# Queries and keys of cross attention split over two 64-row halves of the array, quantised residual rows taken less their mean, all engine orders rewritten

## The chip, the cores and the metric

One Trainium2 chip, eight cores. Each core runs the same program on four of the 32 batch rows; nothing passes between cores. The metric is device time in microseconds of the slowest core.

## The reference

```python
x = x + conv(_layernorm(x))                 # per channel: sum over past tokens of a complex decaying wave
x = x + xattn(_layernorm(x), ctx, ctx, mask)  # 16 heads of 8, softmax over 128 keys, mask -1e9
x = x + ffn(_layernorm(x))                  # silu(gate) * up, then down
# every linear of ffn: fp4_quant_dequant of activation and weight, blocks of 16:
#   scale = max(max|x|/6, 1e-12);  q = grid(|x|/scale) * sign(x) * scale
# shapes: x (32,128,128) f32, ctx (32,128,128), D = 128, F = 352
```

## The kernel before, in words

Batch rows are b = 0 to 3, each 128 tokens by 128 channels. Every engine has its order of steps written out by hand (L403 to L443 for GpSimd, L577 to L662 for ScalarE, L935 to L1111 for VectorE, L1313 to L1448 for TensorE, L271 to L304 for the DMA queue of SyncE); a step waits for semaphores and then issues its instructions, so a waiting step holds up all behind it on its engine.

**Front.** For each row: layernorm 1, a transpose (`turn_x`), a scan along tokens on VectorE (`turn_back`, `scan`, `turn_forward`), back into PSUM (`add_carry`, `add_conv`), a copy to X1 by ScalarE, layernorm 2, a transpose, and `project_q`. Keys and values come once for all rows (`project_k`, `project_v`).

**Parts.** Queries and keys go into the scores as bf16 parts whose sum is nearly fp32: first part, rest, second part, third part (`take_q`, `rest_q`, `second_q`, `third_q`; `keys`, `keys_rest`, `keys_second`, `third_k` on GpSimd). Six pairs of parts are stacked, so a head of 8 channels has 48 contraction rows. Channels lie on partitions and must come to those 48 rows for each head; SBUF to SBUF DMAs do it, six for the keys (`gather_k`, L253) and six for the queries of each of three groups of rows (`gather_q`, L259; two of the first group are issued by GpSimd, L335):

```python
sp.dma_start(KS[c * DK:(c + 1) * DK, :, :], KPARTS[:, part, :])
```

**Attention.** For a row and a group g of four heads, `scores` puts the mask bias (one 512-column matmul, L1209) and four matmuls of 48 rows (L1213) into bank g % 2; VectorE takes maxima over keys (L856). After four groups the 16 negated maxima are split in two bf16 parts, transposed (`turn_max`) and copied (`take_mT`). `scores_T` computes the same scores with keys on partitions into bank 2 + g % 2 (L1192, L1196), `less_max` (L1224) subtracts the maxima by a matmul of 32 rows, ScalarE takes the exponential (L528), and `weigh_v` multiplies with the values in four 32-column tiles at once (L1239). Then a transpose, division by the sums, a transpose, and `project_o` gives X2.

**FFN.** The weights are quantised during attention (GpSimd L358, ScalarE L560, VectorE L833 to L852), then turned (`turn_weights`). Each X2 goes through layernorm 3 (`norm3`), seven steps of `quantise_x`, `turn_xq`, `gate_up`, a Silu on ScalarE, `hidden`, `quantise_h` (its first and last products on GpSimd for rows 0 to 2), `turn_h` and `down`.

`keep_warm` (L1115) issues matmuls of zeros whose output nobody reads.

## Time and profile before

| | us |
|---|---|
| median of two runs | 109.91 (108.29 and 111.53) |
| the profiled execution, its own time | 107.79 |
| its span, slowest core (core 4) | 105.9 |
| its span, fastest core (core 0) | 95.0 |

The span runs from a core's first to its last instruction; the profiled execution's time is 1.9 us above the span of its slowest core. All numbers below are of this one execution.

### The profile page before, as it was taken

The numbers are of one execution on the slowest core, as the hardware profiler recorded it, in microseconds if no ns is written. First come the engines' busy times: TensorE is split into PE (matmuls) and PEld (weight loads), VectorE is DVE, ScalarE is ACT, GpSimd is POOL, SyncE is SP. The second block draws the span as 40 slices with busy tenths as digits, with TensorE's granted clock in tenths as the row PEclk, the third lists the DMA queues.
The fourth block names the chain that finished last, engine by engine and source line by source line (L and its number), as shares of the span: only waits on it lengthen the run. The fifth ranks groups of instructions, "written<-read, shape, count | busy, mean of one in ns | idle before, by whom it ended". The sixth has DMA issues, their size and how long they took to land.

```text
span 105.9 us, 1687 instructions; the slowest of 8 cores (95.0 to 105.9 us)
## 1 busy us (share of the span) xinstructions
PE 92.3 (87%) x602; PEld 51.3 (48%) x608; DVE 59.3 (56%) x188; ACT 40.7 (38%) x100; POOL 31.8 (30%) x48
## 2 busy tenths in 40 slices
PE   4918996797999859999999999999999989659990
PEld 1204784353444425455535574567566536236550
DVE  0995259998406898210440161847336999975710
ACT  5844661233400434222223302548678426143421
POOL 7625138486820699000000020002002225331000
PEclk9995579999999998555555556999999999999999
DMA  2795155557410013400000000000000000000100
GB/s 71 155 275 191 34 69 61 61 64 82 59 25 0 0 32 71 46 6 0 0 0 0 0 6 0 0 3 0 6 0 0 0 3 0 25 0 0 31 25 25
DMA packets 4648, 3.78 MB, mean 36 GB/s; under 512 B 1680, under 2 KB 4112, under 8 KB 4640
## 3 DMA queue, kind: packets, MB, share of 16 engines
q1 hardware_dynamic: 4576, 3.60, 18.6%
q8 instruction: 5, 0.08, 0.3%
q0 software_dynamic: 64, 0.07, 0.3%
q14 instruction: 3, 0.02, 0.1%
HBM read 1.83 MB, written 0.26 MB: 20 GB/s over the span
## 4 chain that ended last, share of the span: by engine, by line
PE 56%; DVE 25%; DMA 5%; ACT 4%; issue 4%; SPq 2%; POOL 1%
PE bank L1127 7%; PE bank L1213 7%; PE bank L1209 6%; PE bank L1224 6%; PE bank L1196 5%; DMA CTXT<-ctx_t 5%; PE bank L1192 5%; PE bank L1239 5%; PE bank L1167 2%; DVE HH L929 2%; DVE M L809 2%; PE bank L1171 2%; SPq L251 2%; PE bank L1258 1%; DVE q_h_norm L917 1%
## 5 line engine op out<-in xcount | busy, mean ns | idle before, releaser
L1127 PE MATMUL bank<-filler 128*128 128x512 bf16 x87 | 24.9, 407 | 1.7 <-POOL filler L310 1.4
L856 DVE TENSOR_REDUCE NM<-bank 128x4 f32<-128x512 f32 x16 | 10.9, 691 | 19.6 <-PE bank L1196 19.5
L315 POOL TENSOR_TENSOR RS<-VE,neg_half 128x1 f32<-128x1 f32 x12 | 7.4, 615 | 41.1 <-DVE VE L754 41.1
L528 ACT ACTIVATE PT<-bank 128x512 f32<-128x512 f32 x16 | 9.4, 597 | 13.3 <-PE bank L1224 13.2
L1127 PEld LDWEIGHTS bank<-filler 128*128 128x128 bf16 x93 | 9.8, 108 | 8.8 <-issue 2.1
L1213 PE MATMUL bank<-QS,KS 48*128 48x128 bf16 x64 | 8.0, 261 | 0.0
L1209 PE MATMUL bank<-IB,MB 128*128 128x512 bf16 x16 | 7.9, 493 | 0.1
L1192 PE MATMUL bank<-MB,IB 128*128 128x512 bf16 x16 | 7.5, 469 | 0.0
L1196 PE MATMUL bank<-KS,QS 48*128 48x128 bf16 x64 | 7.4, 248 | 0.0
L1224 PE MATMUL bank<-MT,SEL 32*128 32x128 bf16 x64 | 7.4, 249 | 0.0
L1213 PEld LDWEIGHTS bank<-QS,KS 48*128 48x128 bf16 x64 | 4.5, 111 | 5.8 <-issue 5.8
L1196 PEld LDWEIGHTS bank<-KS,QS 48*128 48x128 bf16 x64 | 4.2, 106 | 5.4 <-issue 5.4
L1239 PE MATMUL bank<-PT,VZ 128*32 128x128 f32 x128 | 6.3, 348 | 0.0
L1224 PEld LDWEIGHTS bank<-MT,SEL 32*128 32x128 bf16 x64 | 4.3, 105 | 2.7 <-issue 1.7
L1239 PEld LDWEIGHTS bank<-PT,VZ 128*32 128x32 f32 x128 | 4.2, 136 | 1.4 <-issue 1.3
L506 ACT ACTIVATE QPARTS<-bank,LATE_SB 128x128 bf16<-128x128 f32 x4 | 1.5, 368 | 8.6 <-PE bank L1162 8.6
L368 POOL TENSOR_TENSOR q_w_sum<-q_w_norm,q_w_magic 128x384 f32<-128x384 f32 (+1 forms) x3 | 2.7, 891 | 5.5 <-DVE q_w_magic L852 5.5
L388 POOL TENSOR_TENSOR HQ<-q_h_norm,q_h_minus_scale 128x352 f32<-128x352 f32 x3 | 2.4, 784 | 6.4 <-DVE q_h_norm L917 6.4
L778 DVE BATCH_NORM_STATS2 ST<-X 128x6 f32<-128x128 f32 x4 | 1.2, 290 | 5.5 <-ACT X L541 5.5
L1167 PE MATMUL bank<-CTXT,LATE_SB 128*128 128x512 f32 x2 | 2.0, 1126 | 2.4 <-DMA CTXT<-ctx_t 2.4
L383 POOL TENSOR_TENSOR q_h_norm<-HH,q_h_inv 128x352 f32<-128x352 f32 x3 | 2.4, 785 | 3.4 <-DVE q_h_inv L905 3.4
L1290 PE MATMUL bank<-WGU,XQT 128*128 128x352 f32 x8 | 3.2, 486 | 0.2 <-ACT XQT L545 0.2
(150 smaller groups left out, 170.5 us busy)
## 6 DMA issues: line engine op xcount, KB each, us to landing
KS<-KPARTS SPq DMA_DIRECT2D x6, 128.0 KB
WF<-wf SPq DMA_DIRECT2D x1, 560.0 KB, 7.3
QS<-QPARTS SPq DMA_DIRECT2D x6, 64.0 KB
LATE_SB<-late SPq DMA_DIRECT2D x1, 329.5 KB, 5.0
QS<-QPARTS SPq DMA_DIRECT2D x10, 32.0 KB
CTXT<-ctx_t SPq DMA_DIRECT2D x1, 256.0 KB, 5.6
MI<-mask SPq DMA_DIRECT2D x1, 256.0 KB, 6.0
y<-OUT SPq DMA_DIRECT2D x4, 64.0 KB, 1.5
```

Source lines behind the costliest of these rows:

```text
L315: pool.tensor_tensor(rs[b][:], ve[b][:], neg_half[:], ALU.pow).then_inc(rs_done, 1)
L528: act.activation(PT[b % 2][g][:], bank[2 + g % 2][:], ACT.Exp, scale=SCALE).then_inc(exp_done, 1)
L856: dve.tensor_reduce(NM[b][:, G * g:G * (g + 1)], bank[g % 2][:].rearrange("p (j k) -> p j k", j=G), AX_X, ALU.max).then_inc(max_done, 1)
L1127: pe.matmul(spare[:], filler[:, 0:P], filler[:], start=True, stop=True)
L1167: pe.matmul(k_ps, WT[:, 1, :], CTXT[:], start=True, stop=True).then_inc(k_done, 1)
L1192: pe.matmul(acc[:], IB[:], MB[:, row(b)].unsqueeze(1).broadcast_to([P, G, S]), start=True, stop=False, skip_group_check=True)
L1196: mm = pe.matmul(acc[:, j * S:(j + 1) * S], QS[0:KROWS, h, row(b)], KS[0:KROWS, h, row(b)], start=False, stop=(j == G - 1), skip_group_che ...
L1209: pe.matmul(acc[:], MB[:, row(b)], IB[:].unsqueeze(1).broadcast_to([P, G, S]), start=True, stop=False, skip_group_check=True)
L1213: pe.matmul(acc[:, j * S:(j + 1) * S], KS[0:KROWS, h, row(b)], QS[0:KROWS, h, row(b)], start=False, stop=False, skip_group_check=True)
L1224: mm = pe.matmul(acc[:, j * S:(j + 1) * S], SEL[:, h, :], MT[b][:], start=False, stop=(j == G - 1), skip_group_check=True)
L1239: mm = pe.matmul(pv_ps[32 * t:32 * (t + 1), r * S:(r + 1) * S], VZ[:, b, h, :], PT[b % 2][g][:, j * S:(j + 1) * S], start=(e == 0), stop=( ...
L1290: pe.matmul(gate_ps, XQT[b][:], WGU[:, 0, :], start=True, stop=True)
```

## The change

Heads are split in even and odd. Channels of q and k are reordered so that the even heads' channels lie on partitions 0 to 63 and the odd heads' on 64 to 127; a head has 64 contraction rows (six used of every eight, two zero), and matmuls for an even and an odd head alternate, each on its own half of the array and into its own bank. The second and third parts of q and k come from PSUM: TensorE subtracts each part with minus the identity, ScalarE reads what is left. Maxima are written into a tile of 128 columns that is transposed whole, and subtracted in 64-row tiles. Layernorm 3 gives only x less its mean to the quantiser (by ScalarE for rows 0 to 2), and 1/std goes into the scale. Silu becomes a Tanh and one more VectorE product. Masks come row by row; the last row's hidden part uses other PSUM banks; the last output is an addition on VectorE. The source issues 68 fillers instead of 93, and all orders change.

```diff
-            load(X[:, 0:1, :], x[:, 0:1, :], x_in[0])        # SyncE queue
-            load(X[:, 1:B, :], x[:, 1:B, :], x_in[1])
+            load(X[:, 1:2, :], x[:, 1:2, :], x_in[1])        # ahead of early
+            load(X[:, 2:B, :], x[:, 2:B, :], x_in[2])        # x of row 0: ScalarE queue, first_x
...
-                sp.dma_start(KS[c * DK:(c + 1) * DK, :, :], KPARTS[:, part, :]).then_inc(ks_in, 16)
+                sp.dma_start(KS[c:P:DK, :, :], KPARTS[:, part, :]).then_inc(ks_in, 16)
-                sp.dma_start(QS[c * DK:(c + 1) * DK, :, cols], QPARTS[:, part, cols]).then_inc(qs_in[n], 16)
+                sp.dma_start(QS[c:P:DK, :, cols], QPARTS[:, part, cols]).then_inc(qs_in[n], 16)
...
-            clear_v()
-            power1(0)
+            clear_q()                                        # memset of QS, 128x2048 f32; KS on VectorE, clear_k
+            clear_v(0)
+            clear_v(1)
+            power1(0)
...
+            def second_q(b):                                 # ScalarE; third_q the same with q_less 2b+2
+                act.wait_ge(q_less, 2 * b + 1)
+                act.activation(QPARTS[:, 1, row(b)], q_ps, ACT.Identity, bias=bq).then_inc(qp2_ready, 1)
...
-                act.activation(SG[b][:], gate_ps, ACT.Silu).then_inc(sg_ready, 1)
+                act.activation(SG[b][:], gate_ps[b], ACT.Tanh, scale=0.5).then_inc(sg_ready, 1)
+            def gated(b):                                    # VectorE, before hidden
+                dve.scalar_tensor_tensor(GG[b][:], SG[b][:], 1.0, gate_ps[b], ALU.add, ALU.mult).then_inc(gg_ready, 1)
...
-            def norm3(b):                                    # VectorE, waited for rs3 of GpSimd
+            def turned(b):                                   # ScalarE, rows 0 to 2; centred(3) on VectorE
+                act.activation(XC[b][:], X2[b][:], ACT.Identity, bias=MV3[b][:, 0:1], scale=-1.0)
+            def scale_x(b):                                  # waits for rs3, late in the chain
+                dve.tensor_scalar(q_x[b].minus_scale[:], q_x[b].max[:], RS3[b][:], ...
...
+            def last_out():
+                dve.tensor_tensor(OUT[B - 1][:], down_ps[B - 1], X2[B - 1][:], ALU.add).then_inc(last_out_ready, 1)
...
+            def less_q(b, part):                             # TensorE; less_k the same over 512 columns
+                pe.matmul(q_ps, minus_IB[:], QPARTS[:, part, row(b)], start=False, stop=True,
+                          skip_group_check=True).then_inc(q_less, 1)
...
+            def scores(b, r):
+                for e in range(2):
+                    if n >= 1:
+                        pe.wait_ge(max_done, 2 * n - 1 + e)
+                    pe.matmul(bank[e][:], IB[:], MB[:, row(b)].unsqueeze(1).broadcast_to([P, G, S]),
+                              start=True, stop=False, skip_group_check=True)
                 for j in range(G):
+                    for e in range(2):
+                        mm = pe.matmul(bank[e][:, j * S:(j + 1) * S], QS[half(e), G * r + j, row(b)],
+                                       KS[half(e), G * r + j, row(b)],
+                                       start=False, stop=(j == G - 1), skip_group_check=True)
...
+                        mm = pe.matmul(bank[2 + e][:, j * S:(j + 1) * S],      # less_max
+                                       SEL[half(e), l:l + 1].broadcast_to([TILE, S]), MT[b][half(e), :],
+                                       start=False, stop=(j == G - 1), skip_group_check=True)
...
-            keep_warm(10, 'start')
+            keep_warm(9, 'start')
             turn_x(0)
-            project_k()
+            keep_warm(8, 'start')
+            turn_x(1)
+            order_bias()
+            keep_warm(1, 'start')
+            project_k()
...
-            keep_warm(24, 'start')
-            scores(0, 0)
+            less_q(1, 1)
+            scores(0, 0)
```

## Rows read from the trace of the kernel before

**Rows 1.** The page: its first line, busy tenths in 40 slices, clock, DMA share.
```profile
span 105.9 us, 1687 instructions; the slowest of 8 cores (95.0 to 105.9 us)
PE   4918996797999859999999999999999989659990
PEclk9995579999999998555555556999999999999999
DMA  2795155557410013400000000000000000000100
```
**Rows 2.** The page's fourth part, engines: the chain of work that ended last.
```profile
PE 56%; DVE 25%; DMA 5%; ACT 4%; issue 4%; SPq 2%; POOL 1%
```
**Rows 3.** Core 0 by stretches: busy (x count) by engine, clock, DMA share, GB/s.
```profile
5.00:10.00 5.00, 3.02 (x13) 1.45 (x12) 4.62 (x19) 3.11 (x4) 1.89 (x3) 1.00 0.86 273
15.00:20.00 5.00, 4.47 (x26) 2.57 (x26) 4.74 (x18) 1.45 (x5) 4.12 (x8) 1.00 0.57 57
29.00:66.60 37.60, 35.98 (x365) 20.63 (x366) 21.59 (x61) 16.42 (x42) 8.35 (x11) 1.00 0.09 12
66.60:95.00 28.40, 23.45 (x138) 13.51 (x136) 17.76 (x56) 10.81 (x31) 5.78 (x8) 0.94 0.03 10
```
**Rows 4.** Core 4 by stretches: front, attention, tail, and two stretches at 0.50.
```profile
0.00:32.00 32.00, 25.21 (x107) 14.00 (x109) 19.89 (x71) 13.47 (x28) 17.66 (x29) 0.89 0.52 95
32.00:78.90 46.90, 45.32 (x363) 24.71 (x365) 21.65 (x61) 16.45 (x42) 8.35 (x11) 0.75 0.06 10
78.90:105.90 27.00, 21.77 (x136) 12.60 (x136) 17.76 (x56) 10.81 (x31) 5.78 (x8) 1.00 0.04 11
8.00:13.50 5.50, 5.16 (x15) 3.46 (x16) 2.03 (x5) 3.06 (x5) 1.96 (x1) 0.50 0.33 113
41.70:65.60 23.90, 23.90 (x166) 12.22 (x166) 6.07 (x17) 5.88 (x13) 1.44 (x3) 0.50 0.07 9
```
**Rows 5.** Core 0's timeline: start, duration, engine, line, operation; in brackets idle time before.
```profile
10.12 4.82 SPq L257 DMA_DIRECT2D KS<-KPARTS  x6
19.15 0.28 DVE L829 TENSOR_TENSOR QPARTS<-QREST,QPARTS 128x128 bf16<-128x128 f32 x1
29.00 0.38 PE L1192 MATMUL bank<-MB,IB 128*128 128x512 bf16 x1 [0.63 <-DMA QS<-QPARTS]
```
**Rows 6.** Core 0's DMA issues, KB of each, and issue to landing.
```profile
QS<-QPARTS SPq DMA_DIRECT2D x10, 32.0 KB
X<-x_tok SPq DMA_DIRECT2D x1, 64.0 KB, 2.1
```
**Rows 7.** Core 0's timeline of TensorE in attention at full clock.
```profile
60.09 1.08 PE L1239 MATMUL bank<-PT,VZ 128*32 128x128 f32 x32
61.14 0.39 PE L1209 MATMUL bank<-IB,MB 128*128 128x512 bf16 x1
61.46 0.39 PE L1213 MATMUL bank<-QS,KS 48*128 48x128 bf16 x4
61.79 0.39 PE L1209 MATMUL bank<-IB,MB 128*128 128x512 bf16 x1
```
**Rows 8.** Groups by line, core 0, 62 to 66.6: busy, mean ns, idle before.
```profile
L1213 PE MATMUL bank<-QS,KS 48*128 48x128 bf16 x12 | 1.2, 219 | 0.0
```
**Rows 9.** Groups by line and shape, core 4: busy, mean ns, idle before.
```profile
L856 DVE TENSOR_REDUCE NM<-bank 128x4 f32<-128x512 f32 x16 | 10.9, 691 | 19.6 <-PE bank L1196 19.5
L528 ACT ACTIVATE PT<-bank 128x512 f32<-128x512 f32 x16 | 9.4, 597 | 13.3 <-PE bank L1224 13.2
L329 POOL MEMSET VZ<- 128x2048 f32 x1 | 1.8, 1808 | 0.0
L929 DVE TENSOR_TENSOR HH<-SG,bank 128x352 f32<-128x352 f32 x4 | 2.1, 516 | 1.6 <-ACT SG L549 1.6
```
**Rows 10.** Core 4's timeline: a table load and the last steps of the tail.
```profile
79.36 1.28 ACT L549 ACT_TABLE_LOAD   x1
100.39 0.53 DVE L921 TENSOR_TENSOR HQ<-q_h_norm,q_h_minus_scale 128x352 f32<-128x352 f32 x1
```

More of the change, by code:

```diff
@@ L138, in build_decoder @@
         NM = each("NM", [P, H])
[L139 to L141 removed]
+        MS = sb("MS", [P, B, 2, G, H], BF16)
+        MT = each("MT", [P, S], BF16)
+        PT = [[[sb(f"PT{i}_{r}{e}", [P, G * S]) for e in range(2)] for r in range(2)] for i in range(2)]
         OT = each("OT", [P, 2 * S])
@@ L176, in build_decoder @@
         q_h = [Fp4(f"q_h{b}", F) for b in range(B)]
-        x_in = [sem(f"x_in{i}") for i in range(2)]
+        x_in = [sem(f"x_in{i}") for i in range(3)]
         early_in, late_in, ctx_in, mask_in, wf_in = (
@@ L997, in _ @@
+            eps2(0)
+            turn_back(2)
+            norm2(0)
+            turn_forward(1)
+            scan(2)
+            norm1(3)
+            stats2(1)
+            aggregate2(1)
+            turn_forward(2)
+            eps2(1)
+            turn_back(3)
+            norm2(1)
+            scan(3)
+            turn_forward(3)
+            stats2(2)
+            aggregate2(2)
+            eps2(2)
+            weights_max()
+            norm2(2)
+            weights_scale()
             stats2(3)
-            norm2(2)
@@ L1059, in _ @@
             quantise_x(1, 4)
+            scale_x(1)
             quantise_x(1, 5)
@@ L1106, in _, with keep_warm @@
             quantise_h(3, 1)
+            quantise_h(2, 4)
             quantise_h(3, 2)
+            quantise_h(2, 5)
             quantise_h(3, 3)
             quantise_h(3, 4)
+            scale_h(3)
             quantise_h(3, 5)
             quantise_h(3, 6)
+            take_last_h()
+            last_out()
         @block.tensor
         def _(pe):
-            def keep_warm(n, when):
-                spare = bank[2] if when in ("start", "end") else bank[7]
-                if when == "front done":
+            def keep_warm(n, when, b=0):
+                if when == 'queries turned':
+                    pe.wait_ge(xt_ready, b)
+                if when == 'weights taken':
                     pe.wait_ge(xt_ready, B)
-                if when == "weights taken":
                     pe.wait_ge(wd_ready, NT)
-                if when == "end":
+                if when == 'scores done':
                     pe.wait_ge(exp_done, NG * B)
+                spare = bank[7] if when in ('queries turned', 'weights taken') else bank[2]
                 for _ in range(n):
@@ L1216, in less_max, with scores_T @@
-            def less_max(b, g):
-                acc = bank[2 + g % 2]
+                if b == 0:
+                    pe.wait_ge(x1_ready, B)
+                if b == B - 1:
+                    pe.wait_ge(wgu_ready, 2)
+                pe.transpose(mT_ps, MS[:, b].rearrange("p e m h -> p (e m h)"), IB[:]).then_inc(mT_done, 1)
+            def scores_T(b, r):
+                n = 2 * b + r
+                for e in range(2):
+                    if n >= 1:
+                        pe.wait_ge(exp_done, 2 * n - 1 + e)
+                    pe.matmul(bank[2 + e][:], MB[:, row(b)], IB[:].unsqueeze(1).broadcast_to([P, G, S]),
+                              start=True, stop=False, skip_group_check=True)
+                for j in range(G):
+                    for e in range(2):
+                        pe.matmul(bank[2 + e][:, j * S:(j + 1) * S], KS[half(e), G * r + j, row(b)],
+                                  QS[half(e), G * r + j, row(b)],
+                                  start=False, stop=False, skip_group_check=True)
@@ L1359, in _ @@
-            scores_T(0, 2)
-            less_max(0, 2)
-            scores(1, 3)
-            scores_T(0, 3)
-            less_max(0, 3)
+            turn_max(0)
+            less_q(3, 0)
+            keep_warm(2, 'queries turned', 4)
+            less_max(0, 0)
+            scores(1, 0)
+            less_q(3, 1)
+            scores_T(0, 1)
+            less_max(0, 1)
+            scores(1, 1)
             weigh_v(0, 0)
+            weigh_v(0, 1)
+            keep_warm(1, 'queries turned', 4)
+            scores(2, 0)
@@ L1419, in _ @@
             weigh_v(3, 1)
+            keep_warm(1, 'scores done')
             turn_xq(1)
-            keep_warm(2, 'end')
             turn_o(3)
```

879 lines of the change are left out of this document (460 added, 419 removed).

## The prediction

> **What bounds the kernel now.** I read the page's time slices first, then the chain of waits, then cores and stretches. The slices show three stages in the 105.9 us [rows 1]: a front with much DMA, a middle with TensorE full, a tail. In the middle the clock digit falls to 5, the lower of TensorE's two levels, 1.2 GHz. The chain lies on TensorE for 56% and on VectorE for 25% [rows 2].
>
> Core 0 never falls in the middle. Its attention, from the first score at 29.0 to the first gate matmul at 66.6, takes 37.6 us with TensorE busy 35.98 [rows 3]. The same stage on core 4 takes 46.9, with clock 0.50 from 41.7 to 65.6 [rows 4]. So the low clock costs 9.3 us there. VectorE has 21.6 and ScalarE 16.4 us of work in it: TensorE binds. The front took 29.0 on core 0 and 32.0 on core 4; core 4 had 0.50 from 8.0 on [rows 4]. The tail takes 27.0 on core 4, with VectorE busy 17.76; core 0, at a mean of 0.94, takes 28.4 [rows 3, 4].
>
> The front's end is a DMA. On core 0 key gathers are issued from 10.12, the third query part of row 0 is ready at 19.43 (19.15 + 0.28), yet the first score starts at 29.00 after 0.63 us of waiting for a query gather, and 24 fillers had covered the rest [rows 5]. Between lie six key gathers of 128 KB and six query gathers of 32 KB, 960 KB [rows 6], at 57 GB/s with 0.57 of the 16 engines busy; the loads had run at 273 GB/s with 0.86 [rows 3].
>
> **The front.** Each gather now writes 16 partitions, every eighth, instead of 8 neighbours; bytes and pieces stay. The price of that shape is in no row. The bounds are 57 GB/s and the loads' 273. I take twice 57, the near end, because 57 goes with about half the engines. Then 960 KB take 8.4 us, from about 11.3 (the first part of the keys comes some 1.2 later, behind eight fillers and the bias), so to 19.7: no longer the last. What is late next is the queries' own chain: 19.4, plus 2.1 to land, from a 64 KB load [rows 6], is 21.5. GpSimd clears QS for 1.8 us ahead of the first power, by the like-sized memset [rows 9], and VectorE holds the sines' arguments behind `norm1(0)`, which waits for that power; I count 1.0 of it, between 0 and 1.8, as fillers, keys and values stood ahead of the row's conv before. The 24 fillers go, and with them their cover: what TensorE then waits for is this chain. Parts from PSUM replace a VectorE and a ScalarE step by a matmul and a ScalarE step: about even. Moving `weights_max` and the biases behind the layernorms takes work out of the chain; I count nothing. So core 0's front would be 22.5, 6.5 less. Core 4 also gets back 2.0 of its 3.0 us above core 0, since eight fillers now stand where TensorE was idle before its 8.0 us. Front of core 4: 32.0 - 6.5 - 2.0 = 23.5.
>
> The Trainium skill's page "DMA: Bandwidth & Descriptors" (section "Why a DMA increments its semaphore by 16 and not by 1") says that a DMA is spread over the largest number of engines up to 16 that divides the slowest dimension of both sides. By it a gather ran on 8 engines and will run on 16, which agrees with the 0.57; with the same number before and after the front would end at about 28.7.
>
> **Attention.** At full clock a mask matmul is followed by the next group after 0.32 us (61.14 to 61.46), and four 48-row matmuls with their weights take 0.33 (61.46 to 61.79), 81 ns each [rows 7]. There are 64 for scores, 64 transposed, 64 for the maxima: 192 by 81 ns is 15.6 us. If an even and an odd head run side by side, half goes: -7.8. No row has two 64-row tiles. The nearest are the 32-column tiles of `weigh_v`: 32 instructions of 128 fp32 columns in 1.05 us (60.09 to 61.14), 33 ns each [rows 7], so tiles do overlap there. Bounds: no gain (0) and half (-7.8); I take the upper, by that nearest row. The 32 mask matmuls stay. The order puts 13 fillers of 0.22 (512 columns at 2.4 GHz) into the stage instead of 4, and four `less_q`: about 2.3 us, of which half stands in waits: +1.0. Banks come free two at a time, so two maxima of 0.69 or two exponentials of 0.60 [rows 9] stand behind each group where one stood; other matmuls lie between, and I count +0.8 (0 to 3.2, four times the second one's wait). From 37.6: 37.6 - 7.8 + 1.0 + 0.8 = 31.6.
>
> The 23.9 us at 0.50 is the second large term. Core 4 fell at 41.7, after waits, and then stayed low while TensorE was busy 23.90 of 23.90 us with matmuls of 48 and 32 rows [rows 4]. Now 128 rows are in use in a pair. I expect no long fall, but one short one on the slowest of eight cores: +1.4, as core 0's tail at 0.94 is longer than core 4's (28.4 - 27.0).
>
> **The tail.** The table load of 1.28 ahead of the first Silu [rows 10] goes if Tanh shares the exponential's: -1.3 (0 to -1.3). `gated` adds four products of the size of `hidden`, 0.52 each with 0.08 overlap: +1.8 on VectorE, which is the busiest there. Three `norm3` leave it, `scale_x` replaces an equal step, `take_last_h` and `last_out` come: -0.5 net. ScalarE's `turned` and the late wait for the power take GpSimd out of the chain; I count nothing. From the last quantised value at 100.92 to the end 5.0 us pass [rows 10, 1], and I leave them. 27.0 - 1.3 + 1.8 - 0.5 = 27.0.
>
> **Sum.** 23.5 + 31.6 + 1.4 + 27.0 = 83.5 of span, against 105.9; with the 1.9 around it 85.4, against the profiled execution's 107.79. The median of the runs shown is 109.91, 2.1 above that execution; I forecast 86.
>
> **Rivals.**
> 1. The clock falls as before. For: fewer matmuls leave more gaps, and once low, core 4 did not recover for 23.9 us though always busy [rows 4]. Against: pairs use more of the array. Price: 9.3 x 31.6 / 37.6 = 7.8, so 93. Chance 0.20.
> 2. The gathers stay at 57 GB/s: the first score of core 0 comes at 28.7, 6.2 later, so 92. For: the pieces are the same. Chance 0.10.
> 3. The change does not do what it says: even and odd heads run one after the other. +7.8, so 94. Chance 0.07.
> 4. Slower. Each 64-row matmul runs out before the next one on the other half starts. A 48-row matmul lasts 219 ns while the next starts after 81 [rows 7, 8]; 192 of them would cost 192 x (0.219 - 0.081) = 26.5 us beside the lost 7.8, so 120. Against: the column tiles of weigh_v [rows 7] show nothing like it. It decides the sign from 26 us, 136 ns a matmul. Chance 0.05. The Trainium skill's page "TensorEngine Tiling (Array Packing)" (Key Properties) says that changing the tiling mode, not only the tile, drains the engine; that happens here between mask and heads, as it may have before, where the 0.32 for 512 columns leaves about 0.1 us over the 0.21 of the columns [rows 7].
> 5. Both waits shrink more than I count (earlier conv, shorter tail): below 80. Chance 0.07.
>
> **How the numbers follow.** The forecast has 0.51, and its own range is 81 to 91: the bounds of 1.8 for the memset, 3.2 for banks, 1.4 for the clock, 1.3 for the table, not all at once. The range 80 to 97 adds rivals 1 to 3 and leaves out rival 4, most of 5, and sums of two rivals (1 with 2: 99): about 0.2. A measurement of this kernel tells about 2% from no change. Faster by more than that is all but rival 4 and a pile of rivals 1, 2 and 3 with it: 0.93; within 2% 0.02; slower 0.05.
>
> **What would show it.** In the profile after: GB/s near 115 or more while keys are gathered, and a first score at 21 to 25 us; pairs of 64-row matmuls starting about 81 ns apart per pair; a clock row without 24 us of 5; no table load ahead of the first Tanh; VectorE busy about 18 to 19 us in the last 27. A first score after 27 would break the first term, 81 ns per single 64-row matmul the second, a long 0.50 the third.

## The result, and the profile after

The changed kernel takes 75.95 us (median of 11 runs, 74.45 to 78.50) against 108.23 for the kernel before (10 runs, 107.58 to 112.09). The ratio is 0.691, with a 95% interval of 0.688 to 0.694: 31% faster. The forecast was 86 with a range of 80 to 97: the sign was right, the gain was 10 us larger than forecast, and the time lies below the range. The ratio is made from runs in which no core was late; in the others the span of one or more cores is 1.4 to 4 us longer, and these pull the median 1.4 us above the profiled execution's 74.54.

Page of the changed kernel (a core with a span of 71.7 us): first line, TensorE's busy tenths and clock in 40 slices, DMA share, GB/s, and the engines of the chain that ended last.

```profile
span 71.7 us, 1731 instructions; the slowest of 8 cores (71.2 to 72.0 us)
...
PE   2997999999899995999999999999999999999960
...
PEclk9999999999999999999999999999999999999999
DMA  0979831772220023200000000000000001000102
GB/s 3 229 131 241 254 155 32 207 213 75 55 59 20 22 61 99 64 9 0 0 0 9 0 0 0 0 0 0 9 0 5 0 0 41 0 0 0 37 8 65
...
PE 83%; POOL 6%; ACT 5%; issue 1%; DVE 1%; POOLq 0%
```

Against [rows 1] the two runs of 5 in the clock row are gone on every core (mean clocks 0.997 to 1.000), and GB/s reaches 207 to 213 where the key gathers run. The chain now lies on TensorE for 83%, with its fillers (L1229) 18% of the span. Core 5, the slowest, by stage:

```profile
0.00:20.00 20.00, 17.28 (x90) 9.70 (x91) 16.59 (x56) 10.57 (x27) 11.69 (x24) 1.00 0.55 143
20.00:48.90 28.90, 27.95 (x378) 15.48 (x377) 19.49 (x63) 19.44 (x54) 15.33 (x23) 1.00 0.09 21
48.90:72.00 23.10, 20.60 (x134) 12.28 (x132) 17.48 (x61) 9.95 (x30) 6.24 (x8) 1.00 0.05 13
```

| stage | before, core 0 / core 4 [rows 3, 4] | forecast | measured | miss |
|---|---|---|---|---|
| front | 29.0 / 32.0 | 23.5 | 20.0 | -3.5 |
| attention | 37.6 / 46.9 | 31.6 | 28.9 | -2.7 |
| one short clock fall | | 1.4 | 0 | -1.4 |
| tail | 28.4 / 27.0 | 27.0 | 23.1 | -3.9 |
| span | 95.0 / 105.9 | 83.5 | 72.0 | -11.5 |

Every term missed in the same direction. The time around the span was 2.5 us (74.54 less 72.0) where the forecast had 1.9. Below, "first score" is the first mask matmul of attention, "gate" the first gate matmul; in the changed kernel's profiled execution they start at 19.1 to 20.0 (median of the cores 19.6) and 48.1 to 48.9 us. Attention then lasts 28.9 and the tail 23.1 on each of the eight cores, so that a few tenths can be read from a single profile. Stage times below are of one profiled execution; the kernels with one tile, neighbours, the keys' operation, the power, no tail fillers and the weights' maxima ran only that once, masks apart and every second partition twice.

### The profile page after: what moved, and what is told of

Its sections match the earlier page's. It is cut to its first block, busy times and chain, and to the rows that moved or that the text cites. A ratio compares the mean times of both kernels' runs of the same rounds, so it can differ in the third digit from the quotient of the medians.

```text
span 71.7 us, 1731 instructions; the slowest of 8 cores (71.2 to 72.0 us)
## 1 busy us (share of the span) xinstructions
PE 66.1 (92%) x597; PEld 37.6 (52%) x597; DVE 53.5 (75%) x179; ACT 40.0 (56%) x110; POOL 33.2 (46%) x54
## 4 chain that ended last, share of the span: by engine, by line
PE 83%; POOL 6%; ACT 5%; issue 1%; DVE 1%; POOLq 0%
PE bank L1229 18%; PE bank L1372 6%; PE bank L1341 5%; PE bank L1319 5%; PE bank L1427 4%; PE bank L1345 4%; PE bank L1428 3%; PE bank L1323 3%; PE bank L1447 3%; POOL QS L367 2%; POOL VZ L355 2%; PE bank L1391 2%; PE bank L1439 2%; PE bank L1357 2%; PE bank L1277 2%; PE bank L1381 2%
## 5 line engine op out<-in xcount | busy, mean ns | idle before, releaser
L1229 PE MATMUL bank<-filler 128*128 128x512 bf16 x68 | 21.2, 423 | 1.4 <-POOL filler L332 1.4
L1229 PEld LDWEIGHTS bank<-filler 128*128 128x128 bf16 x68 | 7.3, 109 | 7.7 <-issue 4.1
L1341 PE MATMUL bank<-IB,MB 128*128 128x512 bf16 x16 | 5.0, 381 | 0.8 <-ACT PT L601 0.7
L1319 PE MATMUL bank<-MB,IB 128*128 128x512 bf16 x16 | 4.8, 380 | 0.2 <-DMA QS<-QPARTS 0.2
L1372 PE MATMUL bank<-PT,VZ 128*32 128x128 f32 x128 | 4.3, 276 | 0.0
L1427 PE MATMUL bank<-WGU,XQT 128*128 128x352 f32 x8 | 3.3, 498 | 0.0
L1323 PE MATMUL bank<-KS,QS 64*128 64x128 bf16 x64 | 3.2, 219 | 0.0
L1345 PE MATMUL bank<-QS,KS 64*128 64x128 bf16 x64 | 3.2, 219 | 0.0
L394 POOL TENSOR_TENSOR q_w_norm<-WF,q_w_inv 128x384 f32<-128x384 f32 (+1 forms) x3 | 2.4, 820 | 1.5 <-DVE q_w_inv L903 1.5
L1357 PE MATMUL bank<-MT,SEL 64*128 64x128 bf16 x64 | 3.1, 216 | 0.0
L1428 PE MATMUL bank<-WGU,XQT 128*128 128x352 f32 x8 | 3.0, 459 | 0.0
```

The lines of the kernel that those rows point to most:

```text
L1229: pe.matmul(spare[:], filler[:, 0:P], filler[:], start=True, stop=True)
L1319: pe.matmul(bank[e][:], IB[:], MB[:, row(b)].unsqueeze(1).broadcast_to([P, G, S]), start=True, stop=False, skip_group_check=True)
L1323: mm = pe.matmul(bank[e][:, j * S:(j + 1) * S], QS[half(e), G * r + j, row(b)], KS[half(e), G * r + j, row(b)], start=False, stop=(j == G ...
L1341: pe.matmul(bank[2 + e][:], MB[:, row(b)], IB[:].unsqueeze(1).broadcast_to([P, G, S]), start=True, stop=False, skip_group_check=True)
L1345: pe.matmul(bank[2 + e][:, j * S:(j + 1) * S], KS[half(e), G * r + j, row(b)], QS[half(e), G * r + j, row(b)], start=False, stop=False, sk ...
L1357: mm = pe.matmul(bank[2 + e][:, j * S:(j + 1) * S], SEL[half(e), l:l + 1].broadcast_to([TILE, S]), MT[b][half(e), :], start=False, stop=(j ...
```

## Experiments: attention

**Even heads ahead of odd ones.**

```diff
-                for j in range(G):
-                    for e in range(2):
+                for e in range(2):
+                    for j in range(G):      # scores, scores_T and less_max
```

> The changed kernel with the four even heads of each group ahead of its four odd ones (the same 192 matmuls of 64 rows, in the same places, but no longer alternating between the two row tiles). Theory: the halving came from the alternation; a 64-row matmul by itself then takes the 81 ns that the 48-row ones took before and no longer 41, so eight take about 0.65 us instead of 0.33 and the kernel is 192 x 0.040 = 7.8 us longer: about 83.7 us. Rival 1: 64-row matmuls are that fast by themselves, whatever stands beside them: 76 us as before the edit. Rival 2: the tiles are only half the story, a part comes from the adjacent mask matmuls: between 79 and 82.

Measured: attention 29.1 to 29.2 us where no clock fell, +0.2 to +0.3; 78.41 us median of four runs, in which cores were late more often. The order within a group matters nearly nothing: my theory of strict alternation fell. That did not yet tell rival 1 from two tiles that overlap in any order.

**All heads in one tile.**

```diff
-                        mm = pe.matmul(..., QS[half(e), ...], KS[half(e), ...], ...)
+                        mm = pe.matmul(..., QS[half(0), ...], KS[half(0), ...], ...)   # all three
```

> The changed kernel with all 192 matmuls of 64 rows in the upper row tile: those of the odd heads read partitions 0 to 63 too, so half of the scores and maxima are of the wrong heads; number, shapes and order stay. Theory (two row tiles work side by side, in whatever order their matmuls come, and that is what halved the time): with one tile only, eight take at least 8 x 53 ns = 0.43 us (128 columns at 2.4 GHz each), more likely the 81 ns each of the 48-row matmuls before, 0.65 us; attention gets 4 to 8 us longer, spans of 75 to 79 us. Rival (a 64-row matmul is simply faster than a 48-row one, the tiles do nothing): eight still take about 0.24 to 0.33 us and the spans stay at 71.5.

Measured: attention 33.6 us, +4.7, spans 75.9 to 76.9 (one core, at 0.979, 80.0). Timelines of TensorE (start, duration, line, operation; the next start tells how long a group held the engine), first the changed kernel, core 5:

```profile
44.92 0.59 PE L1341 MATMUL bank<-IB,MB 128*128 128x512 bf16 x2
45.45 0.40 PE L1345 MATMUL bank<-QS,KS 64*128 64x128 bf16 x8
45.68 0.39 PE L1357 MATMUL bank<-MT,SEL 64*128 64x128 bf16 x8
46.00 0.44 PE L1381 MATMUL bank<-EARLY_SB,OT 128*128 128x128 f32 x2
```

With one tile, core 5:

```profile
43.97 0.59 PE L1341 MATMUL bank<-IB,MB 128*128 128x512 bf16 x2
44.50 0.62 PE L1345 MATMUL bank<-QS,KS 64*128 64x128 bf16 x8
44.95 0.61 PE L1357 MATMUL bank<-MT,SEL 64*128 64x128 bf16 x8
45.49 0.49 PE L1391 MATMUL bank<-X1B,EARLY_SB 128*128 128x128 f32 x2
```

Eight heads hold the engine for 0.23 us and eight maxima for 0.32; in one tile for 0.45 and 0.54. The two tiles do work side by side. But eight in one tile need 0.54, not the 0.65 of 8 x 81 ns.

**Mask matmuls apart again.**

```diff
                 for e in range(2):
                     pe.matmul(bank[e][:], IB[:], MB[...])
-                for j in range(G):
-                    for e in range(2):
+                    for j in range(G):      # mask, four heads, mask, four heads
```

> The changed kernel with each mask matmul ahead of its own four heads, in scores and transposed scores, in place of two mask matmuls side by side and then eight heads. Same instructions. Theory: two adjacent masks of 512 columns take about 0.53 us where two by themselves took 0.32 each in the kernel before, since the second one's weights load beside the first's columns and the array changes from whole to halves once in place of twice: sixteen pairs by 0.1 us, and four heads of one tile no longer find the other tile's heads beside them (0.24 us for each four instead of for each eight): attention 2 to 4 us longer, spans 73.5 to 75.5. Rival: only the overlap of the heads counts and it survives: less than 1 us.

Measured: attention 34.9 us, +6.0, spans 77.2 to 78.7 where no core was late. Core 5:

```profile
42.49 0.39 PE L1340 MATMUL bank<-IB,MB 128*128 128x512 bf16 x1
42.81 0.39 PE L1343 MATMUL bank<-QS,KS 64*128 64x128 bf16 x4
43.14 0.39 PE L1340 MATMUL bank<-IB,MB 128*128 128x512 bf16 x1
```

That is the pattern of [rows 7], to the hundredth: 0.32 for a mask, 0.33 for four heads, with 64-row halves as with 48 rows. (In the kernel before `scores` is L1192 and L1196, with `bank<-MB,IB`, and `scores_T` is L1209 and L1213, with `bank<-IB,MB`; the description ahead of the prediction has the two the other way round.) The cost of 6.0 is larger than the 2 to 4 us of my theory. Four heads alone hold the engine for 0.33 us, eight matmuls of one tile for 0.54: each further one adds 53 ns, which is 128 columns at 2.4 GHz. Four of them are 0.21, so about 0.12 us of the 0.33 belongs to the step from heads to the next mask. The mask's 512 columns are 0.21 too, so about 0.11 of its 0.32 belongs to the step from mask to heads. So the 81 ns were 53 ns of matmul and 28 of switching.

The Trainium skill's page "TensorEngine Tiling (Array Packing)" (Key Properties) says that changing the tiling mode drains TensorE and that different tiles run in parallel; this run and the one before it agree with both, 0.11 to 0.12 us a step by these rows.

**The exponential's table early.**

```diff
             order_wq()
+            preload()
             keys()
 ...
-            preload()        # behind exps(0, 1, 1)
-            reload()         # behind turned(0)
```

> The changed kernel with the warming exponential of ScalarE put ahead of the keys' first part (10 us), where ScalarE waits for the keys, and the two later ones left out. Theory: the exponential's table load of 1.28 us, which stands in the chain ahead of the first exponential of attention (at 26.3 us), moves into ScalarE's idle time: attention gets up to 1.0 us shorter, 75.0 us. Rival: the front's chain then carries it as in the kernel before (keys' first part 0.3 to 1.3 us later, gathers with it), and the gain is given back: 76 us.

Measured: attention 27.9 us on the six undisturbed cores, -1.0. In the changed kernel the load stood in the chain of core 5 (start, duration):

```profile
26.26 1.28 ACT L601
27.55 0.01 issue
27.56 1.09 ACT PT L601 x2
28.65 0.05 issue
28.70 0.39 PE bank L1341
```

On these cores the first score came at 19.2 to 20.5, median 20.0 against 19.6, so about 0.4 of the gain went back; their spans are 70.2 to 71.5. Yet the median was 77.17 us: two cores started at 22.4 and 22.7 with a clock fall behind it. What that is, the last group of experiments shows.

## Experiments: the front

**Key gathers in halves.**

```diff
-                sp.dma_start(KS[c:P:DK, :, :], KPARTS[:, part, :]).then_inc(ks_in, 16)
+                for i in range(2):
+                    sp.dma_start(KS[64 * i + c:64 * (i + 1):DK, :, :],
+                                 KPARTS[64 * i:64 * (i + 1), part, :]).then_inc(ks_in, 16)
```

> The changed kernel with each of the six key gathers cut in two DMAs, whose destinations are 8 partitions each instead of 16 (still every eighth partition; same bytes, same pieces). Theory: the rate goes by the number of DMA engines that a gather is spread over, and that by the number of destination partitions: with 8 the keys' 768 KB go at 57 GB/s as in the kernel before, 13.5 us from 11 us on, so the first score starts at about 24 to 25 instead of 20 us and the kernel takes about 80 us. Rival: the rate goes by the pieces or by the queue, and the halves run side by side: the first score stays at 20 to 21 (six more issues of 0.4 us on SP), kernel 76 to 77 us.

**Gathers into neighbours.**

```diff
-                sp.dma_start(KS[c:P:DK, :, :], ...)
+                sp.dma_start(KS[16 * c:16 * (c + 1), :, :], ...)      # QS alike
```

> The changed kernel with each gather of keys and queries into 16 neighbouring partitions instead of every eighth one (so the parts of the heads stand in the wrong places; bytes, pieces, engines and order stay). The kernel before moved 57 GB/s with 0.57 of the 16 engines busy, the changed one reaches 210 at 0.76, and the run with eight destination partitions 100 to 120 at 0.33 to 0.43: in GB/s per busy share that is 100, 276 and about 280. Theory: half of the engines explains a factor of 2, and the neighbouring partitions the rest, a piece taking nearly three times as long: with neighbours the rate falls to about 100 per busy share, at most 100 GB/s while keys are gathered, the last key gather lands 4 to 6 us later and the first score starts at 24 to 27 us, spans of 76 to 79. Rival: the rate of a piece has to do with something else that stood beside it in the kernel before (its load of weights): first score at 20 to 21 us, spans 71.5.

**Every second partition.**

```diff
-                sp.dma_start(KS[c:P:DK, :, :], ...)
+                sp.dma_start(KS[c % 2 + c // 2 * 32:c // 2 * 32 + 32:2, :, :], ...)      # QS alike
```

> The changed kernel with each gather into 16 partitions of which every second one is written, within 32 partitions (in place of every eighth, over all 128; the parts of the heads stand in the wrong places; bytes, pieces, engines and order stay). The rates so far while keys are gathered: 57 GB/s into 8 neighbours (kernel before), 106 to 122 into 16 neighbours, 210 at the peak into 16 partitions eight apart. Theory: what counts is how many groups of four neighbouring partitions a gather reaches, 2, 4 and 16 there, and no more than about 28 GB/s go into each; every second one of 32 reaches 8 groups, and the 210 are not held back: first score at 19.6 to 20.0 us, spans 71.5. The Trainium skill's page SBUF - State Buffer (section Door 1: The DMA port swizzle) says that four neighbouring partitions share a port and that a port takes about 27 GB/s; by it the gathers reach 2, 4, 8 and here 8 ports, the same as in the changed kernel. Rival: distance itself counts (partitions within 32 are neighbours too): 120 to 170 GB/s and a first score at 20.5 to 22.

Stretches while keys are gathered (last two columns: DMA share, GB/s). The changed kernel, core 5:

```profile
14.00:16.00 2.00, 1.97 (x12) 1.13 (x11) 1.87 (x7) 1.34 (x6) 0.02 (x1) 1.00 0.76 210
```

Halves of 8 partitions, core 0:

```profile
14.00:16.00 2.00, 1.92 (x14) 1.30 (x14) 1.73 (x8) 1.09 (x5) 0.86 (x2) 1.00 0.36 96
16.00:18.00 2.00, 1.97 (x12) 0.98 (x11) 1.90 (x7) 1.18 (x5) 1.91 (x5) 1.00 0.45 121
```

16 neighbours, core 5:

```profile
14.00:16.00 2.00, 1.97 (x15) 1.30 (x14) 1.73 (x8) 1.09 (x5) 0.83 (x2) 1.00 1.11 122
```

Every second of 32, core 0:

```profile
14.00:16.00 2.00, 1.92 (x14) 1.30 (x14) 1.73 (x8) 1.08 (x5) 0.82 (x2) 1.00 0.72 200
```

GB/s and share in the table are of the stretch 14:16 on all eight cores.

| kernel | destination partitions | GB/s | share | first score, us |
|---|---|---|---|---|
| before | 8 neighbours | 55 to 62 | 0.57 to 0.59 | 29.0 on core 0 |
| 16 neighbours | 16 | 122 to 127 | 1.11 to 1.16 | 21.6 to 22.4 |
| halves | 8, eight apart, two DMAs for one | 96 to 103 | 0.34 to 0.36 | 23.0 to 24.3 |
| every second | 16 of 32 | 200 to 208 | 0.72 to 0.76 | 19.3 to 20.6 on five cores |
| changed | 16, eight apart | 198 to 218 | 0.72 to 0.79 | 19.1 to 20.0 |

The medians were 81.6 us for the halves (five runs), 78.1 for the neighbours (one) and 78.2 for every second one (two, with late cores). 16 neighbours get 0.6 of the rate at a share above 1, and moving them only two apart brings it all back: the distance does not count, and the theory of groups of four holds; beyond eight groups nothing is gained. The neighbours cost less than expected, which was at most 100 GB/s and a first score at 24 to 27. With the spread of the changed kernel but eight partitions to a DMA the rate halves as well, at half the share. My expectation of 57 GB/s for the halves was wrong, since 57 was the price of the neighbours.

The Trainium skill's page "SBUF - State Buffer" (section "Door 1: The DMA port swizzle") says that a port serves two groups of four neighbouring partitions, 32 apart, and takes about 27 GB/s, so what counts is how many ports a range reaches: 2, 4, 8 and 8 here for 8 and 16 neighbours, every second and the changed kernel, by estimate 54, 109, 218 and 218 GB/s, and 4 for each half, 109. The measured rates come in this order; with 2 and 4 ports they are up to 17% above the estimate. By the Trainium skill's page "DMA: Bandwidth & Descriptors" (section "Why a DMA increments its semaphore by 16 and not by 1") each half runs on 8 engines, the same 8 for both; the share of 0.34 to 0.36 agrees. Whether the halves are slow by their 4 ports, one after the other, or by their 8 engines, these runs do not tell apart.

**The keys' operation on GpSimd.**

```diff
+            key_sized()      # waits for kp2_ready, subtracts 128x512 into an unused tile
             power2(0)
```

> The changed kernel with one GpSimd operation more: a subtraction of the keys' size (128x512, about 1.0 to 1.15 us) that waits for the keys' second part and stands ahead of the power of row 0's second layernorm, as the keys' third part did in the kernel before; its result is not used. Theory: in the kernel before this operation, which waited for ScalarE's part behind a table load, held the powers of the layernorms back in GpSimd's queue, and that its leaving shortened the queries' chain is why the front took 3.5 us less than forecast: power of row 0 then starts at about 14.8 instead of 12.9 us, the queries' chain and the first score come 1.5 to 2 us later (21.5 to 22), spans of 73 to 73.5. Rival: GpSimd's order did not matter, the front got shorter by what left VectorE: first score at 20.0 to 20.3.

Measured: first score at 20.6 to 20.9 on six cores, +1.2, attention 28.9 and tail 23.1 unchanged, spans 72.6 to 72.9. GpSimd of core 3 (in brackets the idle time ahead and who ended it):

```profile
12.69 1.15 POOL L380 TENSOR_TENSOR KX<-CTXT,KPARTS 128x512 bf16<-128x512 f32 x1 [1.78 <-ACT KPARTS L565]
13.80 0.55 POOL L338 TENSOR_TENSOR RS<-VE,neg_half 128x1 f32<-128x1 f32 x1
```

The power of row 0 stands behind an operation that waits: it starts at 13.80 us, in the changed kernel on the same core at 12.29. The mechanism holds, but the first score moves by 1.2 instead of the 1.5 to 2 us expected.

**The weights' maxima back.**

```diff
+            weights_max()
             norm2(0)
 ...
-            weights_max()
             norm2(2)
```

> The changed kernel with the blockwise maxima of the weights (one VectorE reduction of 1.3 us) back ahead of row 0's second normalisation, where they stood in the kernel before. Theory: the queries' chain, forecast to be as long as before, is shorter by what left GpSimd (the run with the keys' operation there: 1.2 us) and by this reduction; with it back the normalisation of row 0 (at 13.5 us) starts 0.6 to 1.3 us later and the first score comes at 20.2 to 20.9 in place of 19.6, spans of 72.2 to 73. Rival: the reduction fits into VectorE's waits (0.8 and 0.3 us around it) and the first score stays at 19.6 to 19.9.

Measured: first score at 20.0 to 20.5, median 20.1, so +0.5 with attention and tail unchanged: just below the theory's range, above the rival's.

## Experiments: the tail

**Silu back.**

```diff
-                act.activation(SG[b][:], gate_ps[b], ACT.Tanh, scale=0.5).then_inc(sg_ready, 1)
+                act.activation(SG[b][:], gate_ps[b], ACT.Silu).then_inc(sg_ready, 1)
...
-                dve.scalar_tensor_tensor(GG[b][:], SG[b][:], 1.0, gate_ps[b], ALU.add, ALU.mult)
```

> The changed kernel with Silu in place of Tanh and the gated product, as in the kernel before (scales adapted; one VectorE operation of about 0.5 us less for each of four rows). Theory: a table load of 1.28 us comes back ahead of the first Silu and stands in the chain, VectorE gets 2.0 us less work in a tail that it does not fill: the sum is about +0.5 us, 76.5 us. Rival 1: VectorE sets the tail, so the kernel gets 0.7 us faster (75.3). Rival 2: the load is hidden by the fillers and the tail's chain is elsewhere: no change beyond 0.3 us.

ScalarE of core 5, and the whole tail of core 5 by engines:

```profile
50.39 1.28 ACT L629 ACT_TABLE_LOAD   x1
51.68 0.46 ACT L629 ACTIVATE SG<-bank 128x352 f32<-128x352 f32 x1
```

```profile
49.10:73.50 24.40, 20.64 (x134) 12.40 (x132) 15.88 (x57) 11.19 (x31) 6.21 (x8) 1.00 0.05 13
```

The tail takes 24.4 us, 1.3 more (23.7 to 24.7 on the eight cores), though VectorE has 1.6 less to do (15.88 against 17.48); the median of four runs is 78.41 us. The edit changes both terms at once, so only their sum is measured. But one load can hardly cost more than its 1.28 us, so by this sum it costs its full length and the four products cost nothing, as VectorE had idle time for them. Both rivals fell, and so did the sum of +0.5.

**The power back in the chain.**

```diff
             def quantise_x(b, step):
+                if step == 0:
+                    dve.wait_ge(rs3, b + 1)
```

> The changed kernel with the power of the third layernorm back in each row's chain: the first step of a row's quantisation on VectorE waits for GpSimd's power as well (and the step that gives row 3's variance its epsilon stands ahead of it), as it had to in the kernel before, where the row was scaled first. No operation is added. Theory: that the power now runs beside the maxima and the division is one reason why the tail took 3.9 us less than forecast: each of rows 2 and 3 waits about 0.6 us for the power and about 0.1 to 0.2 us for the two signals, and the stretch from the first gate matmul to the end grows from 23.1 to 24.0 to 24.6 us (spans 72.5 to 73). Rival: the tail's chain is TensorE's with its fillers, the rows wait in their shade: no more than 0.3 us.

Core 0, the tail and two pieces of its chain:

```profile
48.90:73.40 24.50, 20.53 (x132) 12.22 (x132) 17.53 (x61) 9.96 (x30) 6.21 (x8) 1.00 0.04 12
```

```profile
49.91 0.56 POOL RS L337
...
57.33 0.52 POOL RS L337
```

The gate starts at 48.9 as before the edit, the tail lasts 24.5: +1.4, with the same busy times, and the same on six of the eight cores. On the other two it lasts 25.8 and 25.9; on core 3 the last addition ends at 71.5 us as on core 0, so what is longer there is the last store. The theory holds.

**No fillers in the tail** (every `keep_warm` behind `gate_up(0)` out).

> The changed kernel without the fillers behind the last scores (31 matmuls of 512 columns, about 6.9 us of TensorE in a tail of 23.1 us). Theory: they only keep the clock up, and stand in the chain for about 2.6 us (in the profile ahead of the second and the third transposition of the hidden rows); without them TensorE waits in gaps of up to 1.5 us in the tail and its clock falls to 0.50 for a part of it: the tail's matmuls (5 us in its chain) take twice as long there, so spans of 72 to 75 us. Rival: the clock holds without them and the spans are 69.5 to 70.5.

Core 0, and core 3 in two stretches:

```profile
48.10:71.20 23.10, 14.85 (x102) 9.45 (x100) 17.46 (x61) 9.94 (x30) 6.24 (x8) 1.00 0.05 13
```

```profile
48.10:60.00 11.90, 9.36 (x68) 5.54 (x67) 10.91 (x44) 6.53 (x20) 3.45 (x5) 1.00 0.03 7
60.00:73.00 13.00, 8.01 (x35) 6.04 (x33) 6.57 (x18) 3.49 (x10) 2.79 (x3) 0.74 0.06 17
```

On the one core whose clock held, the tail lasts 23.1 us, as with fillers: in the changed kernel they are 27% of that stretch's chain by the profile and cost nothing, since VectorE's chain beside them is as long. On the other seven the clock fell to 0.50 in the last third of the tail (mean of the span 0.94 to 0.955), the tail lasts 24.9, +1.8, and the spans grew to 73.0 to 75.4, part of which is a late first score. The theory holds as to the clock; that the fillers stand in the chain at a cost was wrong.

## Experiments: the clock

**Five fillers in the kernel before.**

```diff
             keep_warm(1, 'front done')
             scores(1, 0)
+            keep_warm(5, 'front done')
             turn_max(0)
```

> The kernel before with five fillers more, ahead of the transposition of the first maxima, where TensorE of core 4 waited for 1.0 us (37.9 to 38.9 us) before its clock fell to 0.50 for 24 us. Nothing of the change is in it. Theory: what TensorE does ahead of the fall matters, so with that wait filled the clock stays up as it did on core 0, whose span was 95.0 us against 105.9: most cores come to about 96 to 98 us and the kernel to 98 to 100. Rival: the fall comes from what TensorE does afterwards (matmuls of 48 and 32 rows), or from other waits: the spans stay at 102 to 106 us and the kernel at 108.

Measured: 98.22 us median of six runs (97.69 to 100.19, against 106.61 to 113.41 of the kernel before beside it), ratio 0.913 (0.900 to 0.926). Core 4, whose clock had been 0.50 from 41.7 to 65.6 us [rows 4], and its whole span:

```profile
50.00:60.00 10.00, 10.00 (x110) 5.98 (x110) 5.50 (x19) 3.93 (x10) 0.55 (x1) 1.00 0.01 2
```

```profile
core 4: 94.6 us, clock 0.981
```

All eight cores come to 93.9 to 96.4 us, as core 0 did before; three of them still have a short fall in attention, of 1.5 us in time. The matmuls of 48 and 32 rows are the same. Of the 32 us between the two kernels, 9.6 can be had by five idle matmuls in one wait. That wait is not enough by itself to make the clock fall, though. In the kernel before, cores 4 and 0 both show it, in the same words, and the clock of core 0 held:

```profile
PE bank L1202 <- DVE MS L866: 1.0, 1, 1.0
```

**Fillers moved ahead of the first score.** On the late cores of the experiments TensorE waits for a query gather:

> The changed kernel with the early exponential (its run: attention 27.9 us in place of 28.9) and with the seven fillers that stood between the keys' projection and the first score put side by side just ahead of the first score. Same instructions. Theory: on the cores that show a lower clock, TensorE had waited 2.4 to 3.1 us for a late query gather at the first score and then ran at 0.50 for about 3 us; with fillers in that wait the clock stays up, so the late cores lose the wait alone. At the same time the queries' chain on TensorE gets up to 1.5 us shorter. Spans of undisturbed cores 70 to 71 us, clock 1.0 on nearly all, kernel 73.5 to 74.5. Rival: seven fillers in a row push the first score back by as much as they give, and 1.5 us do not fill a wait of 2.5, so the clock falls as often: kernel 75 to 76.

> The kernel with the early exponential and fillers ahead of the first score, with four of them in place of seven (0.9 us in place of 1.5). Theory: with seven the clock stayed at 1.0 on all cores but the fillers ran out at 20.8 us, 1.2 us later than the first score of the changed kernel (19.6), so they gave back what the early exponential had won; with four the undisturbed cores come to 70.7 to 71.0 us, and the clock still holds behind a wait of 1 us for a late gather: kernel 74.0 to 74.6. Rival: four are too few, the clock falls on some cores again (spans of 74 to 75), kernel 75.5 to 77.

> The changed kernel once more, beside the run before it, so that both are timed on the same chip in turn: 75 to 76 us, spans of undisturbed cores 71.2 to 72.0, the ratio to the kernel before 0.688 to 0.694. What is asked is the difference to the kernel with four fillers: theory 0.8 to 1.5 us in favour of the latter, rival none.

```diff
             project_k()
-            keep_warm(1, 'start')    # and 2 + 2 + 2 up to the first score
 ...
             less_q(1, 1)
+            keep_warm(7, 'start')    # or 4
             scores(0, 0)
```

The unedited changed kernel, core 0, TensorE's waits and three stretches:

```profile
PE bank L1319 <- DMA QS<-QPARTS: 3.1, 1, 3.1
```

```profile
20.00:22.00 2.00, 0.00 (x0) 0.00 (x0) 0.45 (x3) 0.03 (x1) 0.55 (x1) 0.88 0.09 16
22.00:24.00 2.00, 1.25 (x10) 0.45 (x10) 0.00 (x0) 0.00 (x0) 0.00 (x0) 0.50 0.22 49
24.00:26.00 2.00, 2.00 (x12) 1.19 (x9) 1.66 (x3) 0.45 (x2) 0.00 (x0) 0.50 0.16 33
```

With seven fillers there, the late core 4, in the same two views:

```profile
PE bank L1318 <- DMA QS<-QPARTS: 1.7, 1, 1.7
```

```profile
19.00:22.00 3.00, 1.73 (x9) 0.68 (x9) 1.09 (x6) 0.37 (x1) 0.77 (x2) 1.00 0.15 26
22.00:26.00 4.00, 3.46 (x30) 1.49 (x31) 1.95 (x4) 1.18 (x4) 0.66 (x1) 1.00 0.19 41
```

The gather is as late (first score 22.5), but 1.5 us of the wait are filled, and the clock stays at 1.00.

| kernel | median, us | runs | cores whose mean clock fell below 0.99 | median core span |
|---|---|---|---|---|
| changed, first set | 75.95 | 11 | 4 of 96 | 71.6 |
| changed, again | 76.15 | 7 | 3 of 56 | 71.6 |
| early exponential alone | 77.17 | 4 | 5 of 32 | 71.5 |
| and seven fillers moved | 75.28 | 6 | 0 of 48 | 71.6 |
| and four | 74.59 | 6 | 2 of 48 | 71.2 |

(The first set counts the profiled execution in its clocks.) Seven fillers give back what the early exponential won, as the rival to the first of these theories said in part. Four look like the better trade: 74.59 us beside 76.15 on the same chip. But these are six and seven runs with ranges that overlap (74.37 to 77.07 and 74.53 to 79.39), so the 1.6 us are a hint and not shown; against the kernel before the ratios are 0.688 (0.683 to 0.692) and 0.693 (0.682 to 0.703), which overlap too. What the profile shows is the undisturbed core: 71.1 us instead of 71.6. And the clock still fell on two cores, as the rival had it.

**The last gather on ScalarE's queue.**

```diff
-            gather_q(0, 5)           # SP
+            last_gather()            # ScalarE, behind third_q(0)
```

> As the run before it, and the last query gather of row 0 (32 KB, the third part) is issued by ScalarE instead of SP. Theory: the late gather is late in SP's queue, where its issue took 1.7 to 2.1 us instead of 0.53 and its landing 3.5 to 4.1 instead of 2.0, behind the key gathers; by way of ScalarE's queue, which is empty, it lands 1.9 to 2.3 us after the third part is ready on every core: first score at about 19 us, few late cores, kernel 73 to 74. Rival: the DMA engines themselves or the others of SP's gathers are late: no fewer late cores, and ScalarE loses 0.5 us: 74.5 to 76.

Measured: 75.19 us (six runs), most spans 72.1, 1 of 48 core executions below 0.99. With the fillers ahead of it the first score came at 21.0 to 21.7, 0.5 us later than without the edit, and late cores still occur (73.8 to 74.2 us). The rival is nearer. Why the issue of one or two gathers of a core takes 0.7 to 2.6 us on SP instead of 0.55, and a landing up to 4.4 instead of 2, stays open.

## Why the prediction missed, step by step

**Front, -3.5.** The step "I take twice 57" failed: 57 GB/s went with two four-partition groups, and the changed layout, which reaches eight or more, brings 3.7 times the rate (210). Twice the engines and twice the groups together gave 122 to 127, near the 114 of the forecast; what the engines alone are worth is not shown. By the forecast the gathers were no longer last even so; but that run shows that the forecast's rate would not have sufficed: TensorE then waits 2.5 us for a query gather and the first score comes 2.3 us later. The terms of the chain behind it:
- clock: 1.0 of core 4's 3.0 us was left standing; all cores ran at 1.00, so 1.0 too much.
- "I count 1.0" for the memset of QS: GpSimd's first power starts at 4.89 us in the changed kernel and at 4.56 in the kernel before. 0.7 too much.
- "Parts from PSUM ... about even": wrong by 1.2, by the run with the keys' operation. The sum left out that GpSimd loses an operation too, of 1.15 us. It waited for ScalarE, and the power of row 0 stood behind its wait and its length.
- "Moving weights_max ... I count nothing": 0.5.

Together 3.4 of 3.5, which is partly luck. The trace of the changed kernel shows the chain itself. The third part of row 0's queries, core 5:

```profile
16.81 0.37 ACT L583 ACTIVATE QPARTS<-bank,BQK 128x128 bf16<-128x128 f32 x1 [0.53 <-PE bank L1282]
```

It is ready at 17.2 us, where the forecast had 19.4 + 1.0 = 20.4. Of these 3.2 us the last three terms make 2.4, and 0.8 stays open. The first score follows 2.8 us behind it instead of 2.1, which takes 0.7 back. On cores 4 and 5 TensorE comes to the first score without a wait, on the others after 0.1 to 0.4 us.

**Attention, -2.7.** The direction of the step held, its price was mis-sized. Per group of heads the changed kernel takes 0.54 + 0.33 for scores and 0.54 + 0.33 + 0.22 for the transposed ones with the maxima; eight groups make 15.7 us, where 32 masks by 0.32 and 192 matmuls by 81 ns made 25.8. Of the 10.1, 8.5 lie in the 64-row matmuls (forecast 7.8) and 1.6 in the masks (forecast: "the 32 mask matmuls stay"). About 5 of the 8.5 come from the two tiles at once, by the run with one tile (4.7). The rest comes from switching less often, which the forecast named under rival 4 and did not price: half as often between mask and heads, and no longer between heads and maxima. Core 0 of the kernel before had that step as well:

```profile
62.11 0.39 PE L1213 MATMUL bank<-QS,KS 48*128 48x128 bf16 x4
62.44 0.39 PE L1224 MATMUL bank<-MT,SEL 32*128 32x128 bf16 x4
62.76 0.44 PE L1248 MATMUL bank<-EARLY_SB,OT 128*128 128x128 f32 x2
```

Four heads ahead of the maxima hold the engine for 0.33 us there, as ahead of a mask; in the changed kernel eight heads ahead of eight maxima hold it for 0.23. So 7.8 came near 8.5 by luck, as a sum of two effects of which I knew one, and that one was worth about 5. The additions, which are what is left between 37.6 - 10.1 and the measured 28.9, came to 1.4 instead of 1.8: they hold 1.0 for the exponential's table load, which I had not seen, and so little else. The order has 11 fillers in this stage, not the 13 of the forecast. 1.6 + 0.7 + 0.4 = 2.7.

**Clock.** That the 24 us at 0.50 go was right; the reason given, "pairs use more of the array", was not: the kernel before has no long fall with the same matmuls once one wait is filled. The 1.4 us for a short fall did not show in the profiled execution. They return in the median, where a late gather, and behind the longest waits a fall, adds about as much.

**Tail, -3.9.** "I count nothing" for the power was wrong by 1.4. "-1.3 + 1.8" for Tanh and its product was wrong by 1.8: by the run with Silu the load was worth its 1.3, the products nothing, because I charged them to VectorE as the busiest engine although it had 9.2 us of idle time in 27.0 [rows 4]. The end took 4.5 us instead of 5.0. Together 3.7 of 3.9.

**Rivals.** 1 to 3 did not occur. Rival 4, a drain at each 64-row matmul, did not either; its mechanism is real between mask and heads, and the change pays it half as often. Rival 5, at 0.07, was the truth ("earlier conv, shorter tail"). It deserved more: three terms (parts from PSUM, `weights_max`, the power) were set at nothing although each could only gain, so their errors add up instead of cancelling.

**Signs.** Of what the forecast said would show it, the GB/s, the clock row and the missing table load came as said. The first score at 21 to 25 us did not (19.1 to 20.0), nor 18 to 19 us of VectorE in the last 27 (17.5 in 23.1). The pairs start 58 to 82 ns apart (0.23 or 0.33 for four pairs), around the 81 named.

## What to carry to other kernels

When an operation leaves a queue, price what it held back: its length and its own wait both count. Before an instruction is priced on the busiest engine, look whether a chain through other engines leaves that engine idle time; here four products cost nothing, and a table load and a hop to GpSimd in that chain cost 1.3 and 1.4 us. Put matmuls with the same rows side by side. Put fillers into a wait that is followed by a low clock, and for a gather count the four-partition groups that one DMA reaches.

## What the runs showed of the hardware

- Rate of an SBUF to SBUF gather: 55 to 62, 122 to 127 and 198 to 218 GB/s into 2, 4 and 8 or more groups of four partitions; 96 to 103 with 8 partitions, eight apart, to a DMA.
- 128-column matmuls of 64 rows: 53 ns each in one tile, about 27 in two tiles, in either order; a step between them and 128-row matmuls 0.11 to 0.12 us in either direction.
- After waits of 2.2 to 4.3 us at the first score TensorE's clock was 0.50 for over 3 us on 30 of 33 profiled cores; on three, with waits of 2.5 to 2.7 us, it held.
- On core 4 of the kernel before, the clock fell 2.8 us after a wait of 1.0 us and stayed at 0.50 for 24 us, with TensorE busy throughout; core 0 had the same wait and kept its clock. With fillers in that wait the long fall was gone.
- With fillers moved ahead of the first score a mean clock below 0.99 showed in 3 of 144 core executions, without them in 12 of 184.
